# Folding a first layer norm into the second in an eight-core two-layer decoder kernel

**Trace summary.** One profiled execution on the slowest core, in us unless ns is written; L12 is line 12 of the kernel. 1 busy time (PEld: TensorE's weight loads), 2 busy tenths in 40 slices (PEclk: granted clock), 3 DMA queues, 4 the chain that ended last, 5 costly groups with the idle time before them and its releaser, 6 DMA issues.

```text
span 184.6 us, 2508 instructions; the slowest of 8 cores (183.9 to 184.6 us)
## 1 busy us (share of the span) xinstructions
PE 172.3 (93%) x820; PEld 127.9 (69%) x820; DVE 124.8 (68%) x297; ACT 93.3 (51%) x263; POOL 78.7 (43%) x73
## 2 busy tenths in 40 slices
PE   6698999999999998899999999999999999999980
PEld 2275889888996554378488788888888888784430
DVE  4198877857634487857867997789767945206673
ACT  2039857717624443240563737375786687921401
POOL 6734990790892500050000085649998732600000
PEclk9998888888888888888888888888888888888897
DMA  6889699600055670000000000000000000000000
GB/s 114 263 221 262 219 323 317 194 12 0 0 128 168 199 190 0 0 0 0 5 0 0 0 0 0 4 0 4 0 0 0 4 0 0 0 0 0 0 2 32
DMA packets 9549, 12.28 MB, mean 66 GB/s; under 512 B 1048, under 2 KB 7872, under 8 KB 9280
## 3 DMA queue, kind: packets, MB, share of 16 engines
q1 hardware_dynamic: 9392, 11.98, 22.6%
q10 hardware_dynamic: 144, 0.13, 0.2%
HBM read 11.95 MB, written 0.16 MB: 66 GB/s over the span
## 4 chain that ended last, share of the span: by engine, by line
PE 80%; DVE 10%; ACT 3%; DMA 3%; issue 1%; SPq 1%; DVEq 0%
PE sc L353 32%; PE work L353 24%; PE ov L353 11%; PE tp L357 9%; DMA first<-in_w_qk 3%; PE tp L353 3%; DVE wide L1031 1%; DVE stats L978 1%; PE tp L522 1%; DVE qk_rot L1021 1%; DVE turn L1014 1%; DVE turn L1009 1%; SPq L310 1%; ACT wide L719 1%; DVE mean L980 1%
## 5 line engine op out<-in xcount | busy, mean ns | idle before, releaser
L1541 POOL TENSOR_TENSOR drive<-du,wide 128x1024 f32<-128x1024 f32 x8 | 18.8, 2355 | 20.3 <-DVE x L970 19.8
L1548 POOL TENSOR_TENSOR drive<-drive,wide 128x512 f32<-128x512 f32 x8 | 10.1, 1267 | 39.8 <-DVE drive L1110 39.8
L839 ACT ACTIVATE probs<-sc,neg_max 128x256 f32<-128x256 f32 x32 | 14.9, 471 | 20.1 <-DVE neg_max L1339 20.1
L353 PE MATMUL sc<-second,first 128*128 128x256 f32 x64 | 21.6, 453 | 0.0
L353 PE MATMUL work<-zeros 128*128 128x512 bf16 x64 | 18.8, 458 | 1.7 <-DVE zeros L1358 1.7
L353 PE MATMUL sc<-w_o,inner 128*128 128x256 f32 x64 | 19.4, 437 | 0.0
L353 PE MATMUL work<-x3T,w_q 128*128 128x256 f32 x64 | 18.0, 436 | 0.0
L1339 DVE TENSOR_REDUCE neg_max<-sc 128x2 f32<-128x512 f32 x16 | 11.0, 686 | 10.0 <-PE sc L353 10.0
L353 PE MATMUL ov<-first,v 128*128 128x256 f32 x56 | 17.1, 436 | 0.0
L353 PE MATMUL sc<-zeros 128*128 128x512 bf16 x54 | 16.5, 414 | 0.0
L353 PEld LDWEIGHTS work<-x3T,w_q 128*128 128x128 f32 x64 | 14.2, 222 | 2.6
(11 more groups left out here) (240 smaller groups left out, 364.8 us busy)
## 6 DMA issues: line engine op xcount, KB each, us to landing
w_q<-in_w_q SPq DMA_DIRECT2D x1, 2048.0 KB, 16.7
w_o<-in_w_o SPq DMA_DIRECT2D x1, 2048.0 KB, 21.6
wide<-rows_scratch SPq DMA_DIRECT2D x4, 512.0 KB, 11.2
wide<-rows_scratch SPq DMA_DIRECT2D x4, 256.0 KB, 12.5
first<-in_w_qk SPq DMA_DIRECT2D x2, 256.0 KB, 4.3
w_f<-in_w_f SPq DMA_DIRECT2D x2, 256.0 KB, 7.9
w_k<-in_w_k SPq DMA_DIRECT2D x1, 512.0 KB, 8.9
w_v<-in_w_v SPq DMA_DIRECT2D x1, 512.0 KB, 11.7
```

The lines of the kernel that those rows point to most:

```text
L353: return pe.matmul(out_, lhsT, rhs, start=first, stop=last)
L839: ins = nc.scalar.activation(probs1[:, h % 3, t, :], bk.ap[:, t * T:(t + 1) * T], ACT.Exp, bias=neg_max1[:, h, t:t + 1], accum_out=sums1[: ...
L1541: g.tensor_tensor(drive[:, n % 2, :, :], du[:, e, :].unsqueeze(1).to_broadcast([P, SN, T]), b_rep[:, k, :, :], ALU.mult).then_inc(drive_re ...
L1548: g.tensor_tensor(st, st, c_rep[:, k, :, :], ALU.mult).then_inc(pool_step, 1)
```

**Starting point.**

| what | before |
|---|---|
| time, median of 3 runs | 187.12 us (186.86 to 187.55) |
| profiled execution: its own time / span of its slowest core | 186.41 / 184.6 us |
| spans of the 8 cores | 183.9 to 184.6 us |
| mean granted TensorE clock of the cores | 0.827 to 0.836 |
| busy: TensorE, VectorE, ScalarE, GpSimd | 93%, 68%, 51%, 43% |
| chain that ended last: TensorE, VectorE, ScalarE | 80%, 10%, 3% |

**Computes.**

```python
def _layernorm(x, axis=-1, eps=1e-05):
    m = jnp.mean(x, axis=axis, keepdims=True)
    v = jnp.var(x, axis=axis, keepdims=True)
    return (x - m) / jnp.sqrt(v + eps)

def _L0_ffn_ref(x, weight, bias):            # EPS = 1e-08, QB = 127
    rms = jnp.sqrt(jnp.mean(x * x, axis=-1, keepdims=True) + EPS)
    xn = x / rms
    ...
    x_scale = jnp.max(jnp.abs(xn), axis=-1, keepdims=True) / QB
    x_q = jnp.clip(jnp.round(xn / (x_scale + EPS)), -QB, QB)
    out = jnp.einsum('bsk,nk->bsn', x_q, w_ternary)
    out = out * gamma[:, 0] * x_scale
    return out + bias

x = _layernorm(x + _L0_attn_ref(...))                 # norm 1
x = _layernorm(x + _L0_xattn_ref(x, ctx, ...))        # norm 2; the term is x_logits @ softmax(energy of ctx)
x = _layernorm(x + _L0_ffn_ref(x, ...))               # norm 3; 8-bit, ternary weights
x = _layernorm(x + _L1_attn_ref(x, ...))              # norm 4
x = _layernorm(x + _L1_xattn_ref(ctx, x, ...))        # norm 5; a state space model gated by x
x = _layernorm(x + _L1_ffn_ref(x, ...))               # norm 6; float8 rows, (x * scale).astype(float8_e4m3fn)
```

**Change tried.** Norm 1 is no longer applied. The raw rows r1 are copied out of PSUM, transposed and mixed; their variance is kept (`floor2`, (variance + eps) * eps), and it enters the root of norm 2 in place of the plain epsilon. The quantiser takes its root from the variance of norm 2, in the same Ln, Exp and Newton step, and scales centred rows (`z2`, written by ScalarE with the sign turned, and turned back by the quotient) by both factors. The normalised rows with the bias (`x2b`) are then formed from `z2` behind the quantiser, and the copy of gamma stands behind that. For norm 5, the rows are centred while ScalarE forms its guess; the root is applied together with the float8 scale, and the normalised row for the residual is formed after the overflow check. The counts of matmuls on zeros change, `decays(0)` on ScalarE comes later, and the first product on GpSimd waits for norm 3 rather than norm 1.

```diff
-WARM = {"loads": 8, "rope": 7, "attn_out": 10, "quant": 24, "ffn": 15, "end": 15, "float8": 22}
+WARM = {"loads": 8, "rope": 7, "rows": 2, "rows_T": 2, "quant": 15, "ffn": 15, "end": 15, "float8": 22}
...
-            keep_warm("attn_out")
-            chain_T("x1_T", x1, x1_ready)
+            keep_warm("rows")
+            chain_T("r1_T", r1, None)
+            keep_warm("rows_T")
             for bk in row_bank:
                 wait_free(bk, "ctx_out")
-            rows_add("x1_T", x1T, xattnT, alone=True)
+            rows_add("r1_T", r1T, xattnT, alone=True)
             tern_T()
             gamma_rows()
...
+            def roots_2():
+
+                act.wait_ge(var_ready, nth_root("norm_2"))
+                nc.scalar.activation(roots2[:, 2, :], roots2[:, 0, :], ACT.Ln).then_inc(log_ready, 1)
+                act.wait_ge(log_ready, nth_root("norm_2"))
+                nc.scalar.activation(roots2[:, 3, :], roots2[:, 2, :], ACT.Exp, scale=-0.5).then_inc(guess_ready, 1)
...
             first_half("attn_T", attn0T)
+            drain(row_bank[0], "attn_out", r1[:, 0, :], row_bank[0].ap[:, 0:D])
+            first_half("r1_T", r1T)
             decays(0)
-            root_of_variance("norm_1")
-            first_half("x1_T", x1T)
+            act.wait_ge(tern_ready, 1)
+            for t, bk in enumerate(row_bank):
+                act.wait_ge(bk.full, bk.filled("ctx_out"))
+                act.wait_ge(mean2_ready, t + 1)
+                nc.scalar.activation(z2[:, t, :], bk.ap[:, 0:D], ACT.Identity, scale=-1.0, bias=mean[:, t, 0:1]).then_inc(bk.free, 1)
+            roots_2()
             decays(1)
-            root_of_variance("norm_2")
-            for t in range(TT):
-                act.wait_ge(x2_ready, t + 1)
-                ins = nc.scalar.activation(xr0[:, t, :], x2[:, t, :], ACT.Square, accum_out=f0[:, 0, t:t + 1])
-            ins.then_inc(squares_ready, 1)
-            act.wait_ge(squares_ready, 1)
-            inverse_root("quant", f0[:, 0, :], 1.0 / D, eps[:, 1:2])
...
+            def stats_1():
+
+                for t in range(TT):
+                    dve.wait_ge(row_bank[t].free, row_bank[t].after("attn_out"))
+                    v.bn_stats(stats[:, t, :], r1[:, t, :]).then_inc(dve_step, 1)
+                    dve.wait_ge(dve_step, steps.next())
+                    v.bn_aggr(mean1[:, t, :], stats[:, t, :]).then_inc(dve_step, 1)
+                    n = steps.next()
+                dve.wait_ge(dve_step, n)
+                v.tensor_scalar(floor2[:, :], mean1[:, :, 1], LN_EPS, LN_EPS, ALU.add, ALU.mult).then_inc(dve_step, 1)
+                dve.wait_ge(dve_step, steps.next())
+
+            def stats_2():
+
+                for t, bk in enumerate(row_bank):
+                    dve.wait_ge(bk.full, bk.filled("ctx_out"))
+                    v.bn_stats(stats[:, t, :], bk.ap[:, 0:D]).then_inc(dve_step, 1)
+                    dve.wait_ge(dve_step, steps.next())
+                    v.bn_aggr(mean[:, t, :], stats[:, t, :]).then_inc(mean2_ready, 1)
+                dve.wait_ge(mean2_ready, TT)
+                by_norm, by_quant = roots2[:, 0, 0:TT], roots2[:, 0, TT:2 * TT]
+                v.tensor_tensor(by_norm, mean[:, :, 1], floor2[:, :], ALU.add).then_inc(dve_step, 1)
+                dve.wait_ge(dve_step, steps.next())
+                v.scalar_tensor_tensor(by_quant, by_norm, Q_EPS, mean[:, :, 1], ALU.mult, ALU.add).then_inc(var_ready, 1)
...
             def quant_0():
...
+                dve.wait_ge(var_ready, nth_root("norm_2"))
+                v.tensor_scalar(roots2[:, 1, :], roots2[:, 0, :], -0.5, None, ALU.mult).then_inc(dve_step, 1)
...
+                for t, bk in enumerate(row_bank):
+                    dve.wait_ge(bk.free, bk.after("ctx_out"))
+                    v.tensor_reduce(peak[:, t:t + 1], z2[:, t, :], AX_X, ALU.max, apply_absolute_value=True).then_inc(dve_step, 1)
+                    steps.next()
+                dve.wait_ge(guess_ready, nth_root("norm_2"))
...
+                v.scalar_tensor_tensor(roots2[:, 5, :], roots2[:, 4, :], 1.5, roots2[:, 3, :], ALU.add, ALU.mult).then_inc(dve_step, 1)
+                dve.wait_ge(dve_step, steps.next())
+                v.scalar_tensor_tensor(x_scale, peak, 1.0 / QB, root_q, ALU.mult, ALU.mult).then_inc(dve_step, 1)
+                dve.wait_ge(dve_step, steps.next())
+                v.tensor_scalar(c_inv, x_scale, -1.0, -Q_EPS, ALU.mult, ALU.add).then_inc(dve_step, 1)
+                dve.wait_ge(dve_step, steps.next())
+                v.reciprocal(c_inv, c_inv).then_inc(dve_step, 1)
+                dve.wait_ge(dve_step, steps.next())
+                for t in range(TT):
+                    v.tensor_scalar(xn0[:, t, :], z2[:, t, :], root_q[:, t:t + 1], c_inv[:, t:t + 1],
                                     ALU.mult, ALU.mult).then_inc(dve_step, 1)
...
                     v.tensor_scalar(xq0[:, t, :], xr0[:, t, :], QB, -QB, ALU.min, ALU.max).then_inc(xq0_ready, 1)
+                v.tensor_scalar(q0[:, 3, :], rstd2, -1.0, None, ALU.mult).then_inc(dve_step, 1)
+                dve.wait_ge(dve_step, steps.next())
+                for t in range(TT):
+                    v.scalar_tensor_tensor(x2b[:, t, :], z2[:, t, :], q0[:, 3, t:t + 1], f0_bias[:, :], ALU.mult, ALU.add).then_inc(dve_step, 1)
+                    steps.next()
...
+            def centre_5():
+
+                v.tensor_scalar(d5[:, :], tp[0].ap[:, 0:D], mean[:, 0, 0:1], None, ALU.subtract).then_inc(dve_step, 1)
+                steps.next()
...
-                            ins = v.tensor_scalar(t0, src[:, cut], scale, None, ALU.mult)
+                            ins = v.tensor_scalar(t0, src[:, cut], root_, scale, ALU.mult, ALU.mult)
...
             second_half("attn_T", attn0T)
-            rows, filled = row_tiles("attn_out")
-            norm("norm_1", rows, x1, x1_ready, filled)
-            second_half("x1_T", x1T)
-            dve.wait_ge(tern_ready, 1)
-            rows, filled = row_tiles("ctx_out")
-            norm("norm_2", rows, x2, x2_ready, filled, meanwhile=gamma_drain)
+            drain(row_bank[1], "attn_out", r1[:, 1, :], row_bank[1].ap[:, 0:D])
+            second_half("r1_T", r1T)
+            stats_1()
+            stats_2()
             quant_0()
-            v.tensor_tensor(x2b[:, :, :], x2[:, :, :], f0_bias[:, :].unsqueeze(1).to_broadcast([P, TT, D]), ALU.add).then_inc(dve_step, 1)
-            x2b_step = steps.next()
+            x2b_step = steps.n
+            gamma_drain()
             second_half("xq_T", xq0T)
...
-            norm("norm_5", [tp[0].ap[:, 0:D]], x5[:, :].unsqueeze(1), dve_step)
-            dve.wait_ge(dve_step, steps.next())
-            float8_rows(xq1[:, :], x5[:, :], f1_scale[:, 0:1], f8_x, xq1_ready)
+            row_root("norm_5", [tp[0].ap[:, 0:D]], meanwhile=centre_5)
+            float8_rows(xq1[:, :], d5[:, :], rstd[:, 0:1], f1_scale[:, 0:1], f8_x, xq1_ready)
             float8_overflow(xq1[:, :], xq1_ready)
+            v.tensor_scalar(x5[:, :], d5[:, :], rstd[:, 0:1], None, ALU.mult).then_inc(dve_step, 1)
...
                 if n == 0:
                     pool.wait_ge(du_ready, 2)
-                    pool.wait_ge(x1_ready, TT)
-                if n == 1:
                     pool.wait_ge(x3_ready, TT)
```

More of the change, by code:

```diff
@@ L143, in decoder_kernel @@
         zeros = sb("zeros", [P, 2 * T], BF16)
-        eps = sb("eps", [P, 2])
+        eps = sb("eps", [P, 1])
         w_tern = sb("w_tern", [P, KD, D], BF16)
@@ L191, in decoder_kernel @@
         xattnT = sb("xattnT", [P, TT, T])
[L192 to L196, removed]
+        r1 = sb("r1", [P, TT, D])
+        r1T = attn0T
+        z2 = sb("z2", [P, TT, D])
+        x2b = r1
+        mean1 = sb("mean1", [P, TT, 2])
+        floor2 = sb("floor2", [P, TT])
+        roots2 = sb("roots2", [P, 6, 2 * TT])
+        q0 = sb("q0", [P, 4, TT])
         xn0 = xattnT
         xr0 = inner[:, 18 * P:22 * P].rearrange("p (t n) -> p t n", t=TT)
-        tern = x2
+        tern = z2
         xq0 = sb("xq0", [P, TT, D], BF16)
@@ L233, in decoder_kernel @@
         x5 = sb("x5", [P, D])
+        d5 = xattn[:, 0, :]
         xq1 = sb("xq1", [P, D], BF16)
@@ L248, in decoder_kernel @@
         heads1 = [[f"b_head{h}" for h in range(H) if h % 2 == r] for r in range(2)]
-        work = [bank("work0", ["ctx_qk", "energy", "ctx_T", "ssm_x", "ssm_dt", ("attn_out", 0), ("ctx_out", 0),
+        work = [bank("work0", ["ctx_qk", "energy", "ctx_T", "ssm_x", "ssm_dt", "attn_out", "ctx_out",
                                "ffn", ("q0", 2)] + [f"q{p}" for p in range(2, PAIRS)] + [f"out{h}" for h in OUT_APART] + ["ffn_c"]),
                 bank("work1", [("attn_1", 0), "q1"])]
-        sc = [bank("sc0", ["qk0"] + heads0[0] + [("attn_out", 0), ("ctx_out", 0), "ffn"] + heads1[0]),
+        sc = [bank("sc0", ["qk0"] + heads0[0] + ["attn_out", "ctx_out", "ffn"] + heads1[0]),
               bank("sc1", ["qk1"] + heads0[1] + heads1[1] + ["end"]),
```

(64 more changed lines are left out.)

**Effect.** Faster: a run takes 2.3% less time than it did.

The changed kernel takes 182.82 us (median of 4 runs, 182.55 to 182.99) against 187.19 us (4 runs, 186.86 to 187.55) before: ratio 0.9766, 95% interval 0.9739 to 0.9794, so 3.9 to 4.9 us less. The prediction said 183.3 us, 182.3 to 184.8. A fifth, slow execution of the changed kernel is not in the median: 197.57 us, with one core at a mean clock of 0.768 and 195.8 us, the others at 180.6 to 181.3 us.

The account below looks back on a forecast made before the run. Between 55 and 80 us a serial chain was taken to bind, its zero matmuls as long as the wait they cover. Gains of 2.1 and 2.36 us, together 4.4, less 0.6 give 3.8 us: 183.3 us, range 182.3 to 184.8.

Parts of the forecast that it names:

- Norm 1: Ahead of the first rows' transposes: ten zero matmuls become two, transposes begin about 59.6, not 61.70 us; 2.1 us gained.
- Norm 2 and the quantiser: Ahead of the quantised rows' transposes: 24 zero matmuls become 15, gaining 2.36 us more if VectorE keeps up.
- The give-back: Behind the quantiser: about 1.3 us of VectorE work delays its half of the transposed rows some 0.5 to 0.7 us.
- the sum: Whole kernel: 4.4 us gained less 0.6 us given back, 3.8 us, giving 183.3 us.
- Norm 5: Ahead of the float8 transposes: VectorE's chain loses 0.54 us, but 22 unchanged zero matmuls hold them; nothing reaches the end.
- The second attention: Behind the serial chain: bound by TensorE, it only moves earlier.
- The rival: Behind the chain: idle TensorE's clock falls, some 6 us of work takes twice as long, about 189.5 us; slower: chance 0.03.

Follow-up runs that it names:

- second profile: The kernel before, unchanged, profiled again: full clock on all cores, 170.4 to 172.3 us.

**Why the prediction was right.**

The main cause of the measured 4.37 us (187.19 to 182.82 us) is that the serial chain between the two attentions became 4.33 us shorter at a granted clock of 0.81, from 23.91 to 19.58 us between the transposes of the attention rows and the first key projection; the 93 us behind it only moved earlier. The whole of it takes both halves of the change. With the vector work removed and the matmuls on zeros left at their old counts, 1.84 of the 4.07 us at full clock remain (20.81 us, against 18.58 for the whole change and 22.65 before). With only the zeros cut (10 to 2 and 24 to 15, all vector work as before), nothing is gained and the kernel is 0.7% slower.

- "The change pays only where both the vector work and the zero matmuls ahead of a transpose become shorter": right for the zeros, which alone bring nothing, and too strong for the vector work. At full clock the old zeros were shorter than the old vector work (TensorE idled 0.82 us behind the 24 of them), and shorter vector work alone brings those 1.84 us. At 0.81 zeros and vector work ended together, but with the old zeros two cores still took 1.3 us less than four of the kernel before (183.4 against 184.8 us); no trace shows that stretch at 0.81, so how far the sentence holds there is not shown.
- Norm 1, predicted 2.1 us for transposes that start at about 59.6 instead of 61.70 us: 2.28 us between the transposes, and 0.15 more that the prediction did not have, on the way to the mixing matmul. Both raw tiles are ready when the transposes start, so these run in one go (0.53 us in the chain against 0.73 before, where the second tile was normalised 0.46 us behind the first).
- Norm 2 and the quantiser, predicted 2.36 us for nine zeros fewer, with vector work that just keeps up: 2.36 us. The estimates of the vector work were near: scaling begins at 65.96 (66.3 estimated), and the quantised rows are done at about 67.5 (67.9).
- The give-back, predicted 0.5 to 0.7 us because `x2b` and the copy of gamma now stand ahead of VectorE's half of the transposed rows: 0.46 us at 0.81 and 0.62 at full clock. The mechanism is right, and the 0.6 us of the sum a little too large at 0.81.
- Norm 5, predicted to bring nothing: right. With norm 5 put back as it was, the last 9.27 us at full clock, from the gate's transposes to the store of the output, stay the same on every core. With 16 instead of 22 zeros ahead of the float8 transposes the same stretch falls to 8.39 us, so the zeros, not the vector chain, had set the end.
- The second attention, predicted to be bound by TensorE and only to move earlier: right, 93.35 and 93.34 us from the first key projection to the gate's transposes.
- The rival, an idle TensorE at its lower clock (put at about 189.5 us; its own terms, 6 us more and 3.8 less, give 189.3): not in the changed kernel on the slowest core, whose clock was 0.81 throughout the chain. It is real where the zeros alone are cut: TensorE waits 2.2 us, the clock falls to 0.50, which is 1.2 GHz, and four matmuls take 2.05 instead of 1.10 us. The Trainium skill (TensorE: Matmul & The Clock Gate, "What's actually happening") says that an idle array is gated to 1.2 GHz and that activity releases it. That trace agrees: 0.50 behind the wait, and 1.00 again from 65 us.

What the sum left out lies at the end. In the profiles of both kernels the clock rises from 0.81 to 1.00 at about 173 to 175 us of the span, though the work there came 4.3 us earlier. Stretches of core 1 before (first two lines) and of core 6 after, with the granted clock third from the end:

```profile
172.00:174.00 2.00, 1.69 (x9) 0.96 (x8) 0.77 (x3) 0.30 (x1) 0.00 (x0) 0.81 0.00 0
174.00:176.00 2.00, 2.00 (x10) 0.90 (x9) 1.38 (x6) 0.50 (x2) 0.00 (x0) 0.95 0.00 0
```

```profile
170.00:172.00 2.00, 2.00 (x9) 0.87 (x8) 1.86 (x10) 0.50 (x2) 0.00 (x0) 0.81 0.00 0
172.00:174.00 2.00, 2.00 (x10) 0.84 (x8) 1.86 (x11) 0.00 (x0) 0.00 (x0) 0.89 0.00 0
```

The 22 zeros before the float8 transposes began at 173.7 before and at 169.4 after, so more of them ran at 0.81: 5.45 instead of 4.92 us, and that stands in the chain. This takes 0.53 us from the 4.33, which gives the 3.8 us between the two profiled spans (184.6 and 180.8 us) and agrees with the 3.6 us between the two kernels at that clock on another chip. That the sum also said 3.8 us is luck: the chain gained 0.5 us more than its terms (2.1 and 2.36, which are 4.46 and were added up as 4.4, less 0.6), and the zeros at the end, which it did not have, gave as much back. The medians differ by 4.37 us, some 0.6 more; the timed runs of before lie 0.5 to 1.1 us above their profiled execution (186.41 us), and whether the clock at the end is behind that stays open.

**What to carry to other kernels.**

Matmuls that keep TensorE awake in an in-order program are a second critical path, as long as the wait that they cover: whoever shortens the wait must shorten them too, for neither alone brings the whole (here, at full clock, the vector work alone 1.84 of 4.07 us; the zeros alone made the kernel 0.7% slower). Price a change by the later of the two at each handover, and look for work that a shortened stage pushes ahead of the next handover (0.46 us here). Where such filler still ends behind the vector work, as ahead of the float8 transposes, vector savings are worth nothing until it is cut.

**What the runs showed of the hardware.**

- The granted clock was not one number for all cores: executions of the kernel before on one chip had cores at mean clocks of 0.83, 0.89 and 0.98 to 1.0, and core spans from 170.1 to 185.6 us with it. A mean of 0.89, where it was traced (changed kernel), was the full clock to about 73 us and 0.81 from 76 us to the end of TensorE's work. A filler of 24 matmuls of 512 columns takes 6.48 us at 0.81 and 5.34 at full clock, while the vector work beside it takes the same time (6.75 and 6.74 us from the second tile's statistics to the last quantised row), so which of the two sets the time depends on the clock.
- The clock of 0.81 lies between the two levels of 1.2 and 2.4 GHz. The Trainium skill (TensorE: Matmul & The Clock Gate, "Seeing it yourself", the note on the peak-current limiter) gives 13/16 once three cores of a die run dense matmuls and says that it takes the whole die. The number agrees; the reach does not: in one execution of the changed kernel cores 2 and 3 ran at 0.829 and 0.827, and cores 0 and 1 of the same die at 0.993 and 0.981; and the kernel before ran on all eight cores at 0.979 to 0.998 in its second profile. Nor did it end alike: cores at 0.81 from 14 us on were back at 1.00 by 176 us (first profiles of both kernels), cores at 0.81 only from 76 us on stayed there (10.47 us instead of 9.27 from the gate's transposes to the store).
- After 2.2 us without matmuls (the zeros alone cut, core 5) the granted clock stood at 0.50 from 59 to 63 us, though TensorE was busy again all that time. An idle gap is paid by the work behind it, not by its own length alone. Not every fall has such a gap: core 5 of the changed kernel stood at 0.50 from 54 to 56 us with TensorE counted busy all through the 10 us before, and why stays open.
